# Score terms stored by heads over three DMA queues, first head's rows placed earlier, and the join of the heads moved to SyncE in a fused attention and expert kernel

## What was changed

Stores of the score terms are split: heads 0 and 1 stay on SyncE; heads 2 and 3 go from ScalarE's queue (two last terms from SyncE's); heads 4 to 7 go from GpSimd in steps -1 and 0, and heads 8 to 15, also by GpSimd, in steps 1 to 5 instead of 0 to 2. SyncE places head 0's rows and loads head 2's operands of the maxima before it loads head 1's operands of the scores, and head 0's maxima are copied and split before the last two quarters of the second projections. SyncE takes over the join and the inverses; seven experts' weights are loaded after the last step. In the last two heads TensorE makes all four scores of a pair of tiles before the product of an earlier pair (from the second pair on), in the last head two bias tiles move from VectorE to TensorE, the normalisation comes after the last step, and the projection's first three tiles come before the last product.

```diff
@@ -424,6 +424,10 @@
...
+        def own_by_dve(c, j):
+            return j in OWN_DVE and (c < H - 1 or j < 4)
         def own_unit(j):
...
@@ -522,8 +526,6 @@
...
             load_al(0)
-            load_st(1)
-            load_al(1)
...
@@ -537,6 +539,25 @@
...
                                  m_row[:, r, :]).then_inc(m_in, 16)
+            def join_heads():
+                for s in range(2):
+                    sp.wait_ge(o_stored[s], 16 * H_LOOP // 2)
+                half = P // D
+                sp.dma_start(sum_c[:], os_rows[:, D, :].rearrange("h (a n) -> h a n", n=P)).then_inc(sums_in, 16)
+                sp.dma_start(attT[:, 0, :], os_rows[0:half, 0:D, :]).then_inc(att_in, 16)
+                sp.dma_start(attT[0:D * (H_LOOP - half), 1, :], os_rows[half:H_LOOP, 0:D, :]).then_inc(att_in, 16)
+            def join_inverses():
+                sp.wait_ge(sums_done, 1)
+                sp.dma_start(inv_rows.rearrange("h (a n) -> (h a) n", n=P), sum_c[:]).then_inc(inv_stored, 16)
+                sp.wait_ge(inv_stored, 16)
+                half = P // D
+                for k, (first, last) in enumerate(((0, half), (half, H_LOOP))):
+                    sp.dma_start(inv[0:(last - first) * D, k, :],
+                                 inv_rows[first:last].unsqueeze(1).broadcast_to([last - first, D, T])).then_inc(att_in, 16)
...
@@ -544,8 +565,11 @@
...
                         sp.wait_ge(qk_stored[1], 16 * 4)
+                    if c == 3:
+                        sp.wait_ge(qk_terms[1], 16 * 8)
+                        sp.wait_ge(qk_stored[3], 16 * 4)
                     if c + 1 == HT:
-                        sp.wait_ge(qk_stored[2], 16 * 12)
+                        sp.wait_ge(qk_stored[2], 16 * 4)
                     sp.wait_ge(st_ready, NU * c)
...
@@ -555,14 +579,22 @@
...
                     if c == -1:
-                        sp.wait_ge(qk_terms, 16 * 8)
+                        sp.wait_ge(qk_terms[0], 16 * 8)
+                    if c == 1:
+                        sp.wait_ge(qk_terms[1], 16 * 8)
                     if c + 3 == HT:
-                        sp.wait_ge(qk_stored[2], 16 * 12)
+                        sp.wait_ge(qk_terms[2], 16 * 8)
                     sp.wait_ge(max_used, NT * c + 2 * NT)
...
                 if c == -1:
+                    load_st(1)
+                    load_al(1)
                     sp.wait_ge(qk_split, 4)
-                    store_terms(1, 2, HT, (4, 5))
+                    store_terms(1, 2, 4, (4, 5))
+                if c == H - 2:
+                    join_heads()
+                if c == H - 1:
+                    join_inverses()
...
@@ -657,13 +689,9 @@
...
                 for w in range(2):
-                    store_term(act, w, 0, 2, HT, g).then_inc(qk_terms, 16)
+                    store_term(act, w, 0, 2, 4, g).then_inc(qk_terms[0], 16)
             make_bias_t(1)
             call_table(ACT.Exp)
-            for n in range(4, 8):
-                evac_qk(n, Q1 + n - 4, (n - 4) // 2, 1, n % 2)
-                if 4 < n < 7:
-                    second_part(n - 1, (n - 5) // 2, 1, (n - 1) % 2)
...
@@ -672,15 +700,19 @@
...
-            part_rows(0)
-            second_part(6, 1, 1, 0)
+            for n in range(4, 8):
+                evac_qk(n, Q1 + n - 4, (n - 4) // 2, 1, n % 2)
+                if n == 6:
+                    part_rows(0)
+                if n > 4:
+                    second_part(n - 1, (n - 5) // 2, 1, (n - 1) % 2)
             second_part(7, 1, 1, 1)
...
                     if c >= 0:
-                        if j in OWN_DVE and u == own_unit(j):
+                        if own_by_dve(c, j) and u == own_unit(j):
                             act.wait_ge(own_done, len(OWN_DVE) * c + OWN_DVE.index(j) + 1)
...
@@ -837,11 +869,6 @@
...
             stage_v(1)
-            for n in range(4, 8):
-                rest_of(n, (n - 4) // 2, 1, n % 2)
-                if n > 4:
-                    third_part(n - 1, (n - 5) // 2, 1, (n - 1) % 2)
             def split_rows(g):
...
@@ -850,8 +877,14 @@
...
-            split_rows(0)
+            for n in range(4, 8):
+                if n == 6:
+                    split_rows(0)
+                rest_of(n, (n - 4) // 2, 1, n % 2)
+                if n > 4:
+                    third_part(n - 1, (n - 5) // 2, 1, (n - 1) % 2)
             third_part(7, 1, 1, 1)
...
@@ -886,21 +919,6 @@
...
-            def join_heads():
...
@@ -911,11 +929,22 @@
...
                     make_bias_p(c + 3)
-                if 0 <= c < 3:
+                if c == -1:
+                    for g in range(4):
+                        for w in range(2):
+                            store_term(pool, w, 0, 4, HT, g).then_inc(qk_terms[1], 16)
+                if c == 0:
+                    for g in range(4, 6):
+                        for w in range(2):
+                            store_term(pool, w, 0, 4, HT, g).then_inc(qk_stored[3], 16)
+                if 1 <= c < 4:
                     pool.wait_ge(qk_split, 8)
+                    for g in ((0, 1), (2,), (3,))[c - 1]:
+                        for w in range(2):
+                            store_term(pool, w, 1, HT, H, g).then_inc(qk_terms[2], 16)
+                if 4 <= c < 6:
                     for w in range(2):
-                        for g in (2 * c, 2 * c + 1):
-                            store_term(pool, w, 1, HT, H, g).then_inc(qk_stored[2], 16)
+                        store_term(pool, w, 1, HT, H, c).then_inc(qk_stored[2], 16)
                 if c == 3:
...
@@ -928,22 +957,22 @@
...
                         pool.wait_ge(qk_head[h], 16 * 4)
+                    for n in range(4):
+                        pool.wait_ge(qk_stored[n], 16 * 4)
                     for n in range(3):
-                        pool.wait_ge(qk_stored[n], 16 * (4, 4, 12)[n])
-                    pool.wait_ge(qk_terms, 16 * 8)
+                        pool.wait_ge(qk_terms[n], 16 * 8)
                     pool.wait_ge(al_stored, 16)
...
                     pool.wait_ge(pe_group, N_GROUPS)
-                if c == H - 2:
-                    join_heads()
                 for n in range(first_expert(c), first_expert(c + 1)):
...
             def first_expert(c):
-                return max(0, min(c, H - 3) - C_EXP) + max(0, c - H + 3) * 3
+                return max(0, min(c, H - 3) - C_EXP) + 3 * (c >= H - 2)
             steps(step)
-            load_expert(H - 1)
+            for n in range(first_expert(H), H):
+                load_expert(n)
...
@@ -1054,18 +1083,12 @@
...
                         row_max(*both)
-                    if c >= 0:
+                    if c >= 0 and own_by_dve(c, 2 * p):
                         own_tile(c, 2 * p)
...
                         invert_sums()
-                    if c == H - 1 and p == 2:
-                        normalise_last(H - 2)
-                    if c == H - 1 and p == 3:
-                        dve.wait_ge(att_in, 16 * 4)
-                        normalise(slice(0, P), 0)
-                        normalise(slice(0, P - 2 * D), 1)
...
@@ -1109,6 +1132,10 @@
...
             steps(step)
+            normalise_last(H - 2)
+            dve.wait_ge(att_in, 16 * 4)
+            normalise(slice(0, P), 0)
+            normalise(slice(0, P - 2 * D), 1)
             normalise_last(H - 1)
...
@@ -1391,11 +1418,13 @@
...
                         scores_t(c, 2 * p + 1, 0)
+                    if c >= H - 2 and p >= 1:
+                        scores_t(c, 2 * p + 1, 1)
                     if p == 0 and c >= 1:
...
                         sum_pv(c, p - 1)
-                    if c >= 0:
+                    if 0 <= c < H - 2 or c >= 0 and p == 0:
                         scores_t(c, 2 * p + 1, 1)
...
@@ -1426,7 +1455,7 @@
...
                     pe.wait_ge(exp_done, n - 2)
-                own = u == own_unit(j) and j not in OWN_DVE
+                own = u == own_unit(j) and not own_by_dve(c, j)
                 last = pe.matmul(ps_st[n % 3], k_st[0:R_ALL, ch, s, j * P:j * P + P], q_st[0:R_ALL, s, CH * ch:CH * ch + CH],
...
@@ -1474,11 +1503,11 @@
...
             steps(step)
-            sum_pv(H - 1, 3)
             pe.wait_ge(wo_done, 1)
...
                 project_o(t, 0)
+            sum_pv(H - 1, 3)
             merge_o(H - 1)
...
```

More of the change, by code:

```diff
@@ L306, in adaln_block @@
         qk_head = [sem(f"qk_head{h}") for h in range(2)]
-        qk_stored = [sem(f"qk_stored{n}") for n in range(3)]
-        qk_terms = sem("qk_terms")
+        qk_stored = [sem(f"qk_stored{n}") for n in range(4)]
+        qk_terms = [sem(f"qk_terms{n}") for n in range(3)]
         mx_in = [sem(f"mx_in{s}") for s in range(2)]
```

## The computation

```python
h = _layernorm(x, axis=-1) * (1 + ca) + sa
q = (jnp.einsum('bte,fe->btf', h, Wq) + bq) * d ** -0.5
k = jnp.einsum('bte,fe->btf', h, Wk) + bk
v = jnp.einsum('bte,fe->btf', h, Wv) + bv          # each reshaped to 16 heads
scores = jnp.einsum('bihd,bjhd->bhij', q, k) + slopes[:, None, None] * -abs(j - i)
out = jnp.einsum('bhij,bjhd->bihd', softmax(scores), v).reshape(b, t, e)
x = x + ga * (out @ Wo.T + bo)
h = _layernorm(x, axis=-1) * (1 + cb) + sb
logits = jnp.einsum('bsh,eh->bse', h, router_w) + expert_bias
top_w, top_idx = top_k(softmax(logits), 4)          # weights divided by their sum
out = down_proj(silu(gate_proj(h)) * up_proj(h))    # for the chosen experts
x = x + gb * sum(out[chosen] * top_w)
```

## Baseline

| | |
|---|---|
| Time, median of 3 | 483.95 us (483.75 to 489.32) |
| Profiled execution | 483.65 us, span 481.8 us |
| TensorE (PE) busy | 403.8 us, 84% |
| VectorE (DVE) busy | 289.9 us, 60% |
| ScalarE (ACT) busy | 237.8 us, 49% |
| GpSimd (POOL) busy | 289.9 us, 60% |
| Mean granted TensorE clock | 0.913 |
| Chain that ended last | PE 59%, DMA 13%, DVE 12%, ACT 5%, SyncE's issues 5%, issue 4% |

### Profiler output for the unedited kernel

One profiled execution on the slowest core, in us unless ns is written; L12 is line 12 of the kernel. 1 busy time (PEld: TensorE's weight loads), 2 busy tenths in 40 slices (PEclk: granted clock), 3 DMA queues, 4 the chain that ended last, 5 costly groups with the idle time before them and its releaser, 6 DMA issues.

```text
span 481.8 us, 8501 instructions
## 1 busy us (share of the span) xinstructions
PE 403.8 (84%) x2559; PEld 219.5 (46%) x2560; DVE 289.9 (60%) x674; ACT 237.8 (49%) x502; POOL 289.9 (60%) x291
## 2 busy tenths in 40 slices
PE   3898739999999999999986871889999999999700
PEld 1765214444444444444333770446666666666400
DVE  2953937888888888888812558624334333333255
ACT  1272835777777777777786051033333333333111
POOL 5657626778779877776629300247666666675422
PEclk9599958999999999999999865599999999999955
DMA  7724835677333455555658930022222222232084
GB/s 207 281 40 150 248 113 142 164 193 189 111 105 102 130 169 165 159 169 165 206 156 180 275 111 1 11 65 92 81 87 74 77 79 76 83 77 61 0 286 149
DMA packets 37903, 63.01 MB, mean 131 GB/s; under 512 B 8145, under 2 KB 20871, under 8 KB 37870
## 3 DMA queue, kind: packets, MB, share of 16 engines
q1 hardware_dynamic: 24910, 33.50, 22.6%
q0 software_dynamic: 11600, 26.99, 21.0%
q10 hardware_dynamic: 1360, 2.10, 1.4%
HBM read 46.44 MB, written 18.01 MB: 134 GB/s over the span
## 4 chain that ended last, share of the span: by engine, by line
PE 59%; DMA 13%; DVE 12%; ACT 5%; SPq 5%; issue 4%; POOL 0%; POOLq 0%
PE ps L1567 15%; PE ps L1430 10%; PE ps L1448 8%; PE ps L1577 8%; PE ps L1415 5%; ACT probs L689 4%; DMA al_rows<-w_gu 3%; PE ps L1558 3%; PE ps L1434 2%; PE ps L1551 2%; DVE x_sb L1262 2%; DMA x_sb<-in_x 2%; DMA hT<-inv_rows 2%; DMA kx<-k_rows 1%; DMA qx<-z_rows 1%
## 5 line engine op out<-in xcount | busy, mean ns | idle before, releaser
L1080 DVE CUSTOM_DVE_ANT_0 junk<-ps,bias_t 128x1024 bf16<-128x1024 f32 x128 | 155.4, 1220 | 37.0 <-PE ps L1415 36.9
L689 ACT ACTIVATE probs<-ps 128x512 f32<-128x512 f32 x256 | 139.2, 602 | 52.6 <-DVE ps L1091 41.7
L1430 PE MATMUL ps<-q_st,k_st 122*128 122x512 bf16 x256 | 83.2, 392 | 8.6 <-DMA q_st<-m_row 5.8
L956 POOL DMA_INDIRECT probs<-xn_rows,bias_t x47 | 48.0, 1021 | 54.7 <-DVE bias_t L1233 40.7
L1567 PE MATMUL ps<-w_gu,probs 128*128 x188 | 80.4, 550 | 0.0
L963 POOL DMA_INDIRECT z_rows<-probs,bias_t x47 | 48.1, 1022 | 37.0 <-DVE probs L1254 18.6
L1448 PE MATMUL ps<-probs,v_st 128*32 128x256 f32 x1024 | 69.4, 389 | 0.7 <-ACT probs L689 0.7
L781 POOL TENSOR_SCALAR bias_t<-dist,slopes 128x1920 f32<-128x1920 f32 x13 | 66.4, 5110 | 0.0
L1247 DVE TENSOR_TENSOR probs<-probs,ps 128x224 f32<-128x224 f32 x47 | 18.3, 389 | 79.9 <-ACT probs L749 79.9
L1430 PEld LDWEIGHTS ps<-q_st,k_st 122*128 122x128 bf16 x256 | 21.4, 98 | 66.7 <-ACT probs L689 36.1
L1577 PE MATMUL ps<-w_dn,probs 112*128 x188 | 48.4, 380 | 0.4 <-ACT probs L744 0.4
(11 more groups left out here) (199 smaller groups left out, 493.6 us busy)
## 6 DMA issues: line engine op xcount, KB each, us to landing
k_st<-k_rows SPq DMA_DIRECT2D x32, 192.0 KB, 4.4
qx<-q_rows SPq DMA_DIRECT2D x32, 128.0 KB, 2.6
w_gu<-in_gate_proj POOLq DMA_DIRECT2D x16, 224.0 KB, 3.9
w_gu<-in_up_proj POOLq DMA_DIRECT2D x16, 224.0 KB, 4.2
w_dn<-in_down_proj POOLq DMA_DIRECT2D x16, 224.0 KB, 5.6
q_st<-q_rows SPq DMA_DIRECT2D x16, 192.0 KB, 4.0
kx<-k_rows SPq DMA_DIRECT2D x32, 64.0 KB, 2.5
os_rows<-o_sb SPq DMA_DIRECT2D x14, 128.0 KB
```

The lines of the kernel that those rows point to most:

```text
L689: act.activation(probs[:, j % 4, CH * ch:CH * ch + CH], ps_st[(NU * c + u) % 3], ACT.Exp).then_inc(exp_done, 1)
L956: pool.indirect_dma_start(xg[:, n % 4, :], None, xn_rows, bass.IndirectOffsetOnAxis(ap=tab_i[:, n, 0:1].bitcast(U32), axis=0), bounds_chec ...
L1080: dve.tensor_tensor_reduce(junk[:, n % 2, :], ps_max[n % 2].rearrange("p b n -> p (b n)"), bias_t[:, g % 2, off:off + T], 1.0, -3.0e38, AL ...
L1430: last = pe.matmul(ps_st[n % 3], k_st[0:R_ALL, ch, s, j * P:j * P + P], q_st[0:R_ALL, s, CH * ch:CH * ch + CH], start=True, stop=not own)
```

## Expected

The prediction placed the change's effect at the start of the heads, with the first two heads' row maxima as floor, and at the hand-over to the projection: 483.95 - 5 - 2 = about 477 us, range 470.5 to 482 us.

## On the chip

Run time went up by 4.4%.

| | before | after |
|---|---|---|
| Time, median | 483.95 us (3 runs), 490.5 us (10 runs beside the new kernel) | 506.75 us (10 runs) |
| Ratio | 1 | 1.0439, 95% interval 1.039 to 1.0487 |
| Profiled execution | 483.65 us, span 481.8 us | 509.62 us, span 507.8 us |
| PE busy | 403.8 us | 410.4 us |
| Sums' load issued to inverses landed (chain) | 244.58 to 263.04 us: 18.5 us | 251.13 to 284.63 us: 33.5 us |

The kernel is 4.4% slower, some 21 us (0.0439 x 483.95), where 477 us was forecast. Both kernels scatter by some us (before 483.41 to 494.48 us), so every ratio here compares fast executions alone, and as the new kernel's trace is of a slow one, sizes go by ratios and the traces show where the time lies. 3.3 us of the two traces' difference lie ahead of the first changed instruction (the store of the first heads' keys begins at 34.05 us before and at 37.32 us after).

What follows compares the result with a forecast made beforehand.

Steps and rivals of the forecast that it cites:

- SyncE's queue should be quicker: Hand-over: inverses cross DRAM faster than on GpSimd's queue (4.94 us store, 8.98 us load, 3.44 us TensorE wait).
- the term of 2 us gained at the hand-over: Heads to output projection: quicker queue and two fewer VectorE waits, against earlier weights and a later final product; 2 us gained.
- The strongest way to the other side: Early weights stretch the inverses' load by some 4 us, GpSimd's eight stores eat the start's gain; about 486 us.
- The start's term, 5 us gained: Start of the heads: earlier placing and earlier bias rows cut TensorE's 5.76 us idleness and some later wait; 5 us.
- an earlier landing of the bias rows: Start, an estimate: ScalarE's stores ahead shrink to a third of the bytes, so the 13.11 us store lands earlier.
- placing the first head's rows before other loads: Start: takes SyncE's load issues from 62.62 to 65.55 us out of the chain to head 0's row maxima; 2.9 us.
- the heads in between: Steady heads between start and hand-over: hardly touched by the change.

## Looking back

### Why the prediction was wrong

**Main cause.** The changed kernel is slower because the last seven experts' weights (4.7 MB) now run beside the join of the heads, a chain of dependent transfers: load of the sums, store of their inverses, load of the inverses. With one wait that holds the weights until the inverses have landed, the ratio falls from 1.0439 to 1.0137, that is by about 14.6 of 21 us. In the old kernel GpSimd issued both: blocked in the join, it issued no weights ahead of the inverses' loads, and the weights that followed stood behind those loads in its own queue. So the one queue gave the join precedence, though nothing in the code says so. With the join on SyncE's queue, weights and join are served side by side: the sums' load grew from 2.37 to 6.94 us and the store of the inverses from 4.94 to 16.36, and TensorE's wait for the product grew from 3.44 to 16.41 us. Of the 26.0 us between the two traces 15.0 lie in the join, 3.3 ahead of the first change and 3.3 between there and the join. The last 4.4 lie behind the join; with the changed start alone, the join being as before, 3.8 us more than before are spent there too, so they are not put down to the join.

**The step that failed: "SyncE's queue should be quicker", and with it the term of 2 us gained at the hand-over.** It was assumed from the issuing engine, with no row for these shapes on that queue. With no weights beside it, the join took 20.1 us on SyncE's queue (store 6.44, load 9.21) and 17.7 on GpSimd's (store 4.79, load 8.16), and TensorE waited 7.21 us for the product against 4.32. In the traces SyncE's attention rows, which stand ahead of the store, kept the engines 3 to 6 tenths busy at mostly 70 to 205 GB/s, and GpSimd's mostly 7 to 9 tenths. The Trainium skill, page "DMA: Bandwidth & Descriptors", section "Why a DMA increments its semaphore by 16 and not by 1", says that a transfer is split over as many engines, up to 16, as divide the slowest dimension of both sides, that SyncE's queue takes the lowest-numbered ones, and that GpSimd's takes consecutive ones from a moving start, or for some direct copies all 16. SyncE's shares agree with that for rows led by 8 and by 6 heads (at most 8 of 16 engines for both loads together); which of its two ways GpSimd's queue took is not shown, and no run here changed the shape to try it.

**The strongest way to the other side had the right cause and the wrong transfers, and was mis-sized.** The prediction said that early weights could stretch the inverses' load "by some 4 us". That load was not stretched in the changed kernel (8.52 us against 8.98), as the weights were through by then; the sums' load and the store ahead of it were, and the join went from 18.5 to 33.5 us. Whichever link the weights run beside is slowed: with the weights released once the inverses were stored, it was the load of the inverses (14.86 us, against 9.21 with the weights held longer). The store paid twice, since the attention rows ahead of it in its own queue were slowed too: 6.4 us with those rows alone ahead, 7.2 with the weights alone beside, 16.4 with both. The Trainium skill, page "DMA: Bandwidth & Descriptors", section "Queues, rings and completion order", says that an engine takes turns between the queues that have work for it; the lengthened transfers agree.

**The start's term, 5 us gained, did not come.** It counted on an earlier landing of the bias rows and on placing the first head's rows before other loads. With the changed start alone the kernel was slower, ratio 1.0071 (1.0018 to 1.0123), about 3.4 us. By the traces:
- The smaller stores before the bias rows did let SyncE issue that store sooner (10.6 us after the first heads' keys began their store, 13.8 before), but it took 16.5 us instead of 13.1, so it landed 27.1 us after that point, against 26.9. Fewer bytes beside it did not shorten it: for some 6 us of it (54.6 to 60.7) the engines were busy for one or two tenths and moved 50 to 90 GB/s, so it was not waiting for a share of them.
- Placing the first head's rows earlier in SyncE's order (1.67 us instead of 4.6 after that landing) gained nothing: the 2 KB rows took over 4 us to land, where they had taken under 2, and TensorE's first scores came 8.1 us after the landing of the bias rows, against 7.2. In all six traces with this start the first scores came 34.7 to 36.3 us after the first heads' keys began their store, and 34.1 before. GpSimd's eight stores for heads 4 to 7 began at the same moment and are the likely reason.
- GpSimd's further stores met the loads that feed the maxima: the load of head 5's keys took 6.37 us and TensorE idled 2.51 us for it; before, the longest such load in the chain there (head 4's) took 4.70 us and cost 0.30 us of idleness. In five of the six traces with this start TensorE idled 2.5 to 3.1 us there, and the step in which it did took 14.3 to 17.1 us instead of 11.9; it was longest where the granted clock fell to the lower level after the wait (0.56 on average in the next 6.7 us). In the trace of the changed start alone it idled only 0.20 us.

That the start gained nothing is measured; what share each of these has, and where the kernel with the changed start alone loses its 3.4 us, is not shown. That GpSimd's stores are the reason rests on the traces alone; no run took them away.

**Held:** apart from that one step, the heads in between are unchanged (11.86 us a head in both), and the new order of the last two heads is worth nothing that can be told (ratio 1.0083 with the join and the weights put back on GpSimd's queue, 1.0071 with the order of the last heads put back as well). **Open:** the 0.5% between the join on SyncE with all weights held and the join on GpSimd lies within the intervals, and why the bias rows' store grew by 3 us was not tried.

### What to carry to other kernels

Two streams issued on one queue by one engine have an order; moving one of them to another queue removes it, so before moving a short dependent chain, list what then runs beside each link, and hold the bulk stream with a wait where it has slack (here the first matmul with expert weights ran at 314.72 us before). A chain of small transfers pays the contention at every link, and also for the backlog on its own queue. Do not take a queue to be quicker for its engine: look for a row with the same shape on it, and at the engines' busy share.

### What was not expected of the hardware

A store of 56 KB took more than twice as long with both delays as with either of them: 16.4 us with 896 KB ahead of it in its own queue and weights on another queue beside it, 6.4 with the first alone and 7.2 with the second. The 1.5 MB store of the bias rows has a slow stretch. The transfers of the changed kernel, 48 to 64.4 us (busy share in tenths and GB/s, each a fortieth of the window, 0.41 us):

```profile
DMA  1179999999994545222111111111111869967211
GB/s 72 47 245 337 340 365 355 340 345 365 355 310 155 160 150 150 90 75 80 55 55 50 55 50 50 50 50 50 50 50 50 125 255 370 325 210 245 85 50 50
```

It and the stores of ScalarE's queue beside it move some 340 to 365 GB/s at first, and then for 6 us only 50 to 90, with one or two tenths of the engines busy, until the loads of head 0 join it. Why is not shown.
